# A routed expert layer: 23 tiles of 512 rows become 16 of 512 and 7 of 256

## The chip, the core and the metric

The kernel runs on one core of a Trainium2 chip. A core has five engines that run side by side, each with its own queue of instructions: TensorE (PE: matmuls and their weight loads, PEld), VectorE (DVE), ScalarE (ACT), GpSimd (POOL) and SyncE (SP, which here only issues DMA transfers). Semaphores order them. The metric is the device time of one execution, in microseconds (us).

## What is computed

Two residual blocks over 8 batches of 512 tokens with 128 features: an attention-like block, then a mixture of 8 experts. The change concerns the second one. Cut to that:

```python
logits = xf @ Wg.T + bg                       # 4096 tokens, 8 experts
tp, ti = top_k(softmax(logits), 2)            # two experts for each token
tp = tp / (sum(tp) + 1e-8)
h = gelu(einsum('td,efd->tef', xf, W1) + b1)  # 128 -> 512, exact gelu
y = einsum('tef,edf->ted', h, W2) + b2        # 512 -> 128
out = einsum('ted,te->td', y, w)              # weighted by the two gates
x = x + gb * out
```

Each token needs only its two experts, so there are 8192 (token, expert) pairs to compute.

## The kernel before

The kernel has three stages. In the first (to about 130 us) it runs the attention block and the router batch by batch; VectorE, ScalarE and PE follow an order written out by hand. In it the expert weights are split into a high and a low part and stored in HBM (`w_split`, about 1 MB for each expert). GpSimd scatters each token's row twice into per-expert lists in HBM (`lists`, L374), with its gate and its destination beside it. A list ends at a row count that is known only on the chip, so `tables()` on VectorE works out, for each of 23 tiles, which expert it belongs to and at which list row it starts (`TAB`). 23 is the number that always suffices: 8192 / 512 = 16, plus 7 for the parts left over. Tiles beyond the need read a null list, and padding rows have a destination out of bounds, so that nothing is written for them.

The second stage is the expert loop, one tile of 512 rows after another:

- SP loads the tile's 512 rows (`tile_rows`, L287, 264 KB, ring of 5 buffers) and its expert's weights (`tile_weights`, L279, 1028 KB, ring of 3). `tile_rows(s)` first waits until the scatter of tile s-5 has landed, because its buffer also holds that scatter's destinations; `tile_weights(s)` waits until VectorE has added the bias of tile s-3. Both stand in one queue, rows first.
- PE transposes the rows (`transpose_rows`, L740) while it works on the tile before; VectorE splits them into high and low parts (L1384, L1386).
- For each of 4 chunks of 128 hidden features: three matmuls of 512 columns (`first_product`, L903 to L905), two Gelu passes on ScalarE (L580, L581), a subtraction on VectorE (`hidden_lo`, L1395), and three more matmuls (`second_product`, L916 to L919), which run three chunks behind.
- VectorE adds the bias (`results`, L1403), PE transposes back (`transpose_results`, L740 on another buffer), VectorE multiplies by the gates (`gated_rows`, L1413), and GpSimd scatters the tile's rows to `parts` in HBM with four indirect DMAs of 128 rows (`tile_results`, L383).

Within tile s, PE's order is: first product of chunk 0, transposes of the rows of tile s+1, second product of an earlier chunk, and so on; at chunk 3 it transposes the results of tile s-1. VectorE does the split of tile s+1 after chunk 0, the bias of tile s-1 after chunk 1, its gating after chunk 3. PE starts with 140 warm-up matmuls (`keep_busy`, L725) while it waits for the lists.

In the third stage `parts` is read back (L313), the two expert results of each token are added, scaled and added to the residual, and the output is stored.

The constants that the change touches are `TILES = 2 * TOKENS // TOK + E - 1` (23), `TOK = 512`, `NJ = 4` blocks of 128 rows in a tile.

Of the kernel before, what the change touches and what calls it, by code (L numbers as in the profile page):

```python
# [35 lines left out]

COLS = NB * NJ
# [4 lines left out]
TILES = 2 * TOKENS // TOK + E - 1  # L42
# [8 lines left out]
def adaln_block(nc, x, wqv, wo, bqv, bo, gb, wg, bg, w12, b1, b2, c_t, wmod, mod_dram, w_dram, out):  # L51
    with ExitStack() as ctx:
# [50 lines left out]
        SIDX = sb("SIDX", [P, 2, TILES])  # L103

# [13 lines left out]
        CNT = sb("CNT", [P, 4, E])  # L118
# [104 lines left out]
        def list_tile(row):  # L223
            return lists[ds(row, TOK), :].rearrange("(p q) d -> p (q d)", q=NJ)
# [6 lines left out]
        def _(sp):  # L231
# [42 lines left out]
            def tile_weights(s):  # L274

                if s >= WRING:
                    sp.wait_ge(s_ye, s - WRING + 1)
                e = sp.value_load(TAB[0:1, 1, s:s + 1], min_val=0, max_val=E - 1)
# [31 lines left out]
            for k in range(YRING):  # L310
                sp.wait_ge(sc_y[k], 16 * NJ * ((TILES - 1 - k) // YRING + 1))
# [9 lines left out]
        def _(pool):  # L321
# [15 lines left out]
            def routing_constants():  # L337
# [9 lines left out]
                for k in range(2):  # L347
# [5 lines left out]
                pl.iota(STEP[:], [[TOK, E]], base=0, channel_multiplier=0,  # L353
                        allow_small_or_imprecise_dtypes=True).then_inc(s_rc1, 1)
                pl.iota(SIDX[:, 0, :], [[1, TILES]], base=0, channel_multiplier=0,
                        allow_small_or_imprecise_dtypes=True).then_inc(s_rc1, 1)
                pl.iota(SIDX[:, 1, :], [[TOK, TILES]], base=0, channel_multiplier=0,
                        allow_small_or_imprecise_dtypes=True).then_inc(s_rc1, 1)

            def batch_routed(b):  # L360

                if b == 0:
                    pool.wait_ge(s_rc1, 8)
                pool.wait_ge(s_xn3, b + 1)
                pool.wait_ge(s_pos, b + 1)
# [99 lines left out]
        def _(act):  # L465
# [104 lines left out]
            def gelus(s):  # L570
                for n in range(CH):
# [8 lines left out]
                    nc.scalar.activation(HF[:, slot, :], bank[slot][:], ACT.Gelu, bias=bias)  # L580
                    nc.scalar.activation(HH[:, slot, :], bank[slot][:], ACT.Gelu, bias=bias).then_inc(s_gelu, 1)  # L581
# [136 lines left out]
        def _(pe):  # L718
# [19 lines left out]
            def transposes(dst, src):  # L738
                for j in range(NJ):
                    last = nc.tensor.transpose(tok(dst, j), src(j), IDENT[:])  # L740
                return last
# [144 lines left out]
            def transpose_rows(s):  # L886

                pe.wait_ge(ld_xi[s % XRING], 16 * (s // XRING + 1))
                if s > 0:
                    pe.wait_ge(s_xl, s)  # L890
                transposes(bank[6], lambda q: XI[:, s % XRING, q * ROW:q * ROW + P]).then_inc(s_xt, 1)

            def first_product(s, n):
# [9 lines left out]
                mm(bank[g % RING][:], hi, XH[:, s % 2, :], start=True, stop=False)  # L903
                mm(bank[g % RING][:], hi, XL[:, s % 2, :], start=False, stop=False)  # L904
                mm(bank[g % RING][:], lo, XH[:, s % 2, :], start=False, stop=True).then_inc(s_pre, 1)  # L905

            def second_product(s, n):

                g = s * CH + n
                y = bank[4 + s % 2]  # L910
# [5 lines left out]
                mm(y[:], hi, HH[:, g % RING, :], start=(n == 0), stop=False)  # L916
                mm(y[:], lo, HH[:, g % RING, :], start=False, stop=False)  # L917
                pe.wait_ge(s_hl, g + 1)
                mm(y[:], hi, HL[:, g % RING, :], start=False, stop=(n == CH - 1)).then_inc(s_used, 1)  # L919

            def transpose_results(s):
# [4 lines left out]
                transposes(bank[7], lambda q: tok(YT[:, s % 2, :], q)).then_inc(s_yt, 1)  # L926
# [110 lines left out]
        def _(dve):  # L1037
# [74 lines left out]
            def routing_constants():  # L1112
# [9 lines left out]
                for e in range(E):  # L1122
                    last = v.memset(EROW[:, :, e:e + 1], float(LIST * e))
# [128 lines left out]
            def tables():  # L1252

                count, tiles, last_tile, weight = (CNT[:, k, :] for k in range(4))
                linked = [0]

                def link(ins):
# [5 lines left out]
                dve.wait_ge(s_rc1, 8)  # L1263
# [4 lines left out]
                link(v.tensor_tensor(TW[:, 0:E, :], NTOT.unsqueeze(2).to_broadcast([P, E, E]),  # L1268
                                     STEP[:].unsqueeze(1).to_broadcast([P, E, E]), ALU.is_gt))
                link(v.tensor_reduce(tiles, TW[:, 0:E, :], AX.X, ALU.add))  # L1270
                v.tensor_scalar(weight, tiles, -float(TOK), float(LIST), ALU.mult, ALU.add)
                link(v.tensor_tensor(TW[:, 0:E, :], tiles.unsqueeze(1).to_broadcast([P, E, E]), TRI8[:], ALU.mult))
                link(v.tensor_reduce(last_tile, TW[:, 0:E, :], AX.X, ALU.add))

                link(v.tensor_tensor(TW[:], last_tile.unsqueeze(1).to_broadcast([P, TILES, E]),
                                     SIDX[:, 0, :].unsqueeze(2).to_broadcast([P, TILES, E]), ALU.is_le))
                link(v.tensor_reduce(TS[:, 0, :], TW[:], AX.X, ALU.add))
                v.tensor_scalar(TAB[:, 1, :], TS[:, 0, :], float(E - 1), None, ALU.min)
                link(v.tensor_tensor(TW[:], TW[:], weight.unsqueeze(1).to_broadcast([P, TILES, E]), ALU.mult))
                link(v.tensor_reduce(TS[:, 1, :], TW[:], AX.X, ALU.add))  # L1280
                link(v.tensor_tensor(TS[:, 2, :], TS[:, 1, :], SIDX[:, 1, :], ALU.add))
                v.tensor_scalar(TAB[:, 0, :], TS[:, 2, :], float(NULL), None, ALU.min).then_inc(s_tab, 1)
# [96 lines left out]
            def rows_split(s):  # L1379
# [4 lines left out]
                v.tensor_copy(XH[:, s % 2, :], bank[6][:]).then_inc(s_xh, 1)  # L1384
                dve.wait_ge(s_xh, s + 1)
                v.tensor_tensor(XL[:, s % 2, :], bank[6][:], XH[:, s % 2, :].bitcast(F32),  # L1386
                                ALU.subtract).then_inc(s_xl, 1)

            def hidden_lo(g):

                slot = g % RING
# [3 lines left out]
                v.tensor_tensor(HL[:, slot, :], HF[:, slot, :], HH[:, slot, :].bitcast(F32),  # L1395
                                ALU.subtract).then_inc(s_hl, 1)

            def results(s):
# [4 lines left out]
                v.tensor_scalar(YT[:, s % 2, :], bank[4 + s % 2][:],  # L1403
# [3 lines left out]
            def gated_rows(s):  # L1407

                dve.wait_ge(s_yt, s + 1)
                if s >= YRING:  # L1410
                    dve.wait_ge(sc_y[s % YRING], 16 * NJ * (s // YRING))
                gate = XI[:, s % XRING, :].rearrange("p (q c) -> p q c", c=ROW)[:, :, P + 1:P + 2]
                v.tensor_tensor(YS[:, s % YRING, :, :], per_token(bank[7][:]), gate.to_broadcast([P, NJ, P]),  # L1413
                                ALU.mult).then_inc(s_ys, 1)
# [289 lines left out]
```

## Time and profile before

| what | us |
|---|---|
| median of 3 runs | 367.98 (367.42 to 370.57) |
| the profiled execution | 366.93 |
| its span, first to last instruction | 365.2 |
| PE busy in the span | 278.2 (76%) |
| DVE busy | 259.6 (71%) |
| ACT busy | 212.4 (58%) |
| POOL busy | 160.7 (44%) |

The profile is one execution. Busy time is the time in which an engine worked on instructions of the program; ends of matmuls are modelled. A timeline row gives start and duration in us, engine, line, operation, output and inputs, and in brackets how long the engine had been idle and what released it. SPq rows are the issue of a transfer, not the transfer. The granted clock is TensorE's, as a share of 2.4 GHz. DMA shares are of 16 DMA engines.

### The profile page before, as it was taken

Reading aid. Unit: us, or ns where it says so; the run is one execution under the profiler, and the core shown is the slowest. Engines: PE = TensorE matmul, PEld = TensorE weight load, DVE = VectorE, ACT = ScalarE, POOL = GpSimd, SP = SyncE. Lnnn points to the kernel's source line nnn. Section 1 sums busy time; section 2 is a strip of 40 time slices with the busy share of each in tenths; the row PEclk is TensorE's granted clock in tenths of the full one; section 3 lists DMA queues with packets and bytes.
Section 4 is the critical chain, followed back from the end, with each engine's and each line's share of the span. In section 5 each row is a group of like instructions: output and inputs, shape, how many; then the busy total and the mean of one; then the engine's idle time right before and its main releaser. Section 6 shows DMA issues by size and latency. Waiting matters only on the chain.

```text
span 365.2 us, 5542 instructions
## 1 busy us (share of the span) xinstructions
PE 278.2 (76%) x1546; PEld 219.8 (60%) x1546; DVE 259.6 (71%) x782; ACT 212.4 (58%) x411; POOL 160.7 (44%) x181
## 2 busy tenths in 40 slices
PE   6579999999675404978999799899999998994000
PEld 3368889797474302856777577676676776772000
DVE  2978989999989596014777668677777776673097
ACT  3478999879576400006776667666776776680000
POOL 4000000773777777700265646556545564566300
PEclk9959999999885555996999999999999999998555
DMA  7699256550175358154457665666656757700395
GB/s 225 202 359 265 87 193 230 190 173 31 48 242 170 139 190 271 54 185 174 138 162 210 195 251 190 218 219 206 226 183 226 256 164 218 254 31 1 121 374 194
DMA packets 30964, 68.13 MB, mean 187 GB/s; under 512 B 6758, under 2 KB 11134, under 8 KB 27862
## 3 DMA queue, kind: packets, MB, share of 16 engines
q1 hardware_dynamic: 25056, 59.14, 48.6%
q0 software_dynamic: 4992, 8.54, 6.9%
q8 instruction: 12, 0.20, 0.2%
q10 hardware_dynamic: 886, 0.10, 0.2%
q14 instruction: 18, 0.15, 0.1%
HBM read 46.26 MB, written 23.33 MB: 191 GB/s over the span
## 4 chain that ended last, share of the span: by engine, by line
PE 24%; DMA 20%; DVE 19%; issue 13%; ACT 11%; POOL 9%; SPq 2%; POOLq 1%; DVEq 0%; ACTq 0%
DMA parts<-V,WORK 9%; DMA WORK<-lists 6%; PE bank L740 5%; POOL lists L374 5%; DMA WORK<-w 4%; POOL parts L383 4%; PE bank L916 2%; PE bank L919 2%; DVE ARENA L1403 2%; PE bank L917 2%; ACT XS L557 2%; ACT V L499 2%; PE bank L905 2%; PE bank L904 2%; PE bank L903 2%
## 5 line engine op out<-in xcount | busy, mean ns | idle before, releaser
L383 POOL DMA_INDIRECT parts<-V,WORK x92 | 91.9, 999 | 94.0 <-DVE V L1413 72.4
L580 ACT ACTIVATE ARENA<-bank,WB 128x512 f32<-128x512 f32 x92 | 63.4, 689 | 86.1 <-PE bank L905 80.3
L374 POOL DMA_INDIRECT lists<-XS,POS x64 | 64.9, 1015 | 85.7 <-issue 83.4
L1395 DVE TENSOR_TENSOR HL<-ARENA,HH 128x512 fp32r<-128x512 f32 x92 | 63.3, 688 | 46.0 <-ACT HH L581 46.0
L581 ACT ACTIVATE HH<-bank,WB 128x512 fp32r<-128x512 f32 x92 | 62.6, 681 | 0.0
L916 PE MATMUL bank<-HH,WB 128*128 128x512 f32 x92 | 40.2, 437 | 0.0
L903 PE MATMUL bank<-XH,WB 128*128 128x512 f32 x92 | 37.2, 405 | 1.6 <-DVE XL L1386 1.6
L904 PE MATMUL bank<-XL,WB 128*128 128x512 f32 x92 | 37.0, 403 | 0.0
L905 PE MATMUL bank<-XH,WB 128*128 128x512 f32 x92 | 37.0, 402 | 0.0
L919 PE MATMUL bank<-HL,WB 128*128 128x512 f32 x92 | 36.4, 395 | 0.0
L917 PE MATMUL bank<-HH,WB 128*128 128x512 f32 x92 | 36.3, 395 | 0.0
L725 PE MATMUL bank<-IDENT 128*128 128x256 bf16 x152 | 20.5, 305 | 17.1 <-DMA lists<-XS,POS 14.2
L740 PE MATMUL bank<-IDENT,ARENA 128*128 128x128 f32 x156 | 26.2, 297 | 9.1 <-ACT ARENA L499 4.9
L740 PEld LDWEIGHTS bank<-IDENT,ARENA 128*128 128x128 f32 x156 | 18.8, 151 | 20.8 <-DVE ARENA L1403 14.1
L1384 DVE CAST XH<-bank 128x512 fp32r<-128x512 f32 x23 | 15.7, 684 | 20.1 <-PE bank L740 20.1
L725 PEld LDWEIGHTS bank<-IDENT 128*128 128x128 bf16 x152 | 16.4, 109 | 20.5 <-DMA lists<-XS,POS 14.3
L740 PE MATMUL bank<-IDENT,WORK 128*128 128x128 f32 x92 | 14.9, 286 | 8.8 <-DMA WORK<-lists 8.8
L903 PEld LDWEIGHTS bank<-XH,WB 128*128 128x128 f32 x92 | 17.8, 193 | 5.9 <-issue 1.8
L905 PEld LDWEIGHTS bank<-XH,WB 128*128 128x128 f32 x92 | 17.8, 193 | 4.2
L904 PEld LDWEIGHTS bank<-XL,WB 128*128 128x128 f32 x92 | 17.7, 193 | 4.1
L740 PEld LDWEIGHTS bank<-IDENT,WORK 128*128 128x128 f32 x92 | 10.9, 144 | 15.0 <-DMA WORK<-lists 13.3
L919 PEld LDWEIGHTS bank<-HL,WB 128*128 128x128 f32 x92 | 17.3, 188 | 4.2
(171 smaller groups left out, 537.2 us busy)
## 6 DMA issues: line engine op xcount, KB each, us to landing
WB<-w_split SPq DMA_DIRECT2D x23, 1028.0 KB, 5.6
w_split<-WORK SPq DMA_DIRECT2D x16, 512.0 KB, 3.2
WORK<-lists SPq DMA_DIRECT2D x23, 264.0 KB, 3.8
WORK<-w SPq DMA_DIRECT2D x16, 256.0 KB, 4.3
ARENA<-parts SPq DMA_DIRECT2D x8, 512.0 KB, 6.7
lists<-PAD SPq DMA_DIRECT2D x9, 264.0 KB, 2.8
ROWS<-mod_dram SPq DMA_DIRECT2D x1, 2240.0 KB, 10.8
X<-x SPq DMA_DIRECT2D x8, 256.0 KB, 5.4
```

The costliest lines, as they stand in the source:

```text
L374: pl.indirect_dma_start(lists, bass.IndirectOffsetOnAxis(POS[:, k, a:a + 1].bitcast(U32), 0), XS[:, k, a, :], None, bounds_check=NULL - 1, ...
L383: pl.indirect_dma_start(parts, bass.IndirectOffsetOnAxis(at, 0), YS[:, s % YRING, q, :], None, bounds_check=2 * TOKENS - 1, oob_is_err=Fal ...
L580: nc.scalar.activation(HF[:, slot, :], bank[slot][:], ACT.Gelu, bias=bias)
L581: nc.scalar.activation(HH[:, slot, :], bank[slot][:], ACT.Gelu, bias=bias).then_inc(s_gelu, 1)
L740: last = nc.tensor.transpose(tok(dst, j), src(j), IDENT[:])
L903: mm(bank[g % RING][:], hi, XH[:, s % 2, :], start=True, stop=False)
L904: mm(bank[g % RING][:], hi, XL[:, s % 2, :], start=False, stop=False)
L905: mm(bank[g % RING][:], lo, XH[:, s % 2, :], start=False, stop=True).then_inc(s_pre, 1)
L916: mm(y[:], hi, HH[:, g % RING, :], start=(n == 0), stop=False)
L917: mm(y[:], lo, HH[:, g % RING, :], start=False, stop=False)
L919: mm(y[:], hi, HL[:, g % RING, :], start=False, stop=(n == CH - 1)).then_inc(s_used, 1)
L1395: v.tensor_tensor(HL[:, slot, :], HF[:, slot, :], HH[:, slot, :].bitcast(F32), ALU.subtract).then_inc(s_hl, 1)
```

## The change

Of the 23 tiles 16 keep 512 rows and 7 get 256. `tables()` gives each expert its full tiles of 512 rows, then one more big tile to those with the largest remainders until 16 are given out, and covers what is left with tiles of 256 rows. Weights are loaded for each tile as before, 1 MB for a small one too. The tiles run in the order `ORDER`: two big ones, a small one, and so on; small ones stand at places 2, 5, 8, 11, 14, 17 and 22 (counted from 0). Rings, waits and the order on every engine stay. What belongs to a small tile has half the columns or blocks: its row load, transposes, splits, matmuls, Gelu passes, bias, gating, and two scatters instead of four. The wait counts of the scatters follow. `tables()` grows from 14 to 33 VectorE instructions, and there are two more index constants on GpSimd and eight small memsets on VectorE in the first stage.

```diff
-TILES = 2 * TOKENS // TOK + E - 1
+BIG, SMALL = 2 * TOKENS // TOK, E - 1
+TILES = BIG + SMALL
+HALF = TOK // 2
+ORDER = (0, 1, 16, 2, 3, 17, 4, 5, 18, 6, 7, 19, 8, 9, 20, 10, 11, 21, 12, 13, 14, 15, 22)
...
+        def blocks(s):
+            return NJ if ORDER[s] < BIG else NJ // 2
+        def width(s):
+            return blocks(s) * P
+        def scattered_rows(s):
+            return sum(16 * blocks(k) for k in range(s % YRING, s + 1, YRING))
...
             def tile_rows(s):
                 if s >= XRING:
-                    sp.wait_ge(sc_y[(s - XRING) % YRING], 16 * NJ * ((s - XRING) // YRING + 1))
-                row = sp.value_load(TAB[0:1, 0, s:s + 1], min_val=0, max_val=NULL)
-                sp.dma_start(XI[:, s % XRING, :], list_tile(row)).then_inc(ld_xi[s % XRING], 16)
+                    sp.wait_ge(sc_y[(s - XRING) % YRING], scattered_rows(s - XRING))
+                row = sp.value_load(TAB[0:1, 0, ORDER[s]:ORDER[s] + 1], min_val=0, max_val=NULL)
+                sp.dma_start(XI[:, s % XRING, 0:blocks(s) * ROW], list_tile(row, blocks(s))
+                             ).then_inc(ld_xi[s % XRING], 16)
...
-                for q in range(NJ):
+                for q in range(blocks(s)):
                     at = XI[:, s % XRING, q * ROW + P:q * ROW + P + 1].bitcast(U32)
...
-                    nc.scalar.activation(HF[:, slot, :], bank[slot][:], ACT.Gelu, bias=bias)
+                    nc.scalar.activation(HF[:, slot, 0:n_rows], bank[slot][:, 0:n_rows], ACT.Gelu, bias=bias)
...
-                mm(bank[g % RING][:], hi, XH[:, s % 2, :], start=True, stop=False)
+                dst, xh, xl = (t[:, 0:width(s)] for t in (bank[g % RING], XH[:, s % 2, :], XL[:, s % 2, :]))
+                mm(dst, hi, xh, start=True, stop=False)
...
-                v.tensor_tensor(HL[:, slot, :], HF[:, slot, :], HH[:, slot, :].bitcast(F32),
+                v.tensor_tensor(HL[:, slot, 0:n_rows], HF[:, slot, 0:n_rows], HH[:, slot, 0:n_rows].bitcast(F32),
...
             def tables():
...
+                link(v.scalar_tensor_tensor(out=over, in0=rest, scalar=0.0, in1=RANK[:], op0=ALU.is_gt, op1=ALU.add))
+                v.tensor_reduce(TS[:, 0, 0:1], full, AX.X, ALU.add)
+                link(v.scalar_tensor_tensor(out=rank, in0=rest, scalar=float(HALF), in1=over, op0=ALU.is_gt, op1=ALU.add))
+                link(v.tensor_tensor(TW[:, 0:E, :], square(rank), rank.unsqueeze(2).to_broadcast([P, E, E]), ALU.is_ge))
+                link(v.tensor_reduce(over, TW[:, 0:E, :], AX.X, ALU.add))
+                link(v.tensor_scalar(over, over, TS[:, 0, 0:1], float(BIG), ALU.add, ALU.is_le))
+                link(v.tensor_tensor(big, full, over, ALU.add))
...
```

## Rows read from the trace of the kernel before

**Rows 1.** Engines by stretch, the expert loop: us, PE, PEld, DVE, ACT, POOL busy, clock, DMA, GB/s

```profile
175.00:335.00 160.00, 147.72 (x697) 112.72 (x695) 114.26 (x174) 109.32 (x173) 87.04 (x87) 1.00 0.58 191
```

**Rows 2.** PE's waits in the loop: us in total, times, longest us

```profile
PE bank L740 <- DMA WORK<-lists: 6.3, 8, 2.3
PE bank L740 <- DVE ARENA L1403: 3.0, 15, 0.8
```

**Rows 3.** SP's queue from 155 to 345 us, its waits, same columns

```profile
SPq L286 <- DMA parts<-V,WORK: 58.9, 18, 6.2
```

**Rows 4.** Timeline of one round, tiles 10 to 13, all engines

```profile
230.90 0.66 PE L740 MATMUL bank<-IDENT,WORK 128*128 128x128 f32 x4 [0.91 <-DMA WORK<-lists]
...
237.10 0.39 PE L903 MATMUL bank<-XH,WB 128*128 128x512 f32 x1
237.33 0.39 PE L904 MATMUL bank<-XL,WB 128*128 128x512 f32 x1
...
241.94 0.75 DVE L1403 TENSOR_SCALAR ARENA<-bank,WB 128x512 f32<-128x512 f32 x1
...
243.10 1.03 POOL L383 DMA_INDIRECT parts<-V,WORK  x1 [0.30 <-issue]
243.43 0.34 SPq L279 DMA_DIRECT2D WB<-w_split  x1
243.94 0.39 PE L903 MATMUL bank<-XH,WB 128*128 128x512 f32 x1
...
249.20 0.34 SPq L287 DMA_DIRECT2D WORK<-lists  x1
...
252.21 0.66 PE L740 MATMUL bank<-IDENT,WORK 128*128 128x128 f32 x4 [0.59 <-DMA WORK<-lists]
```

**Rows 5.** Timeline, PE: transposes of the rows of tiles 5 and 20

```profile
192.99 0.66 PE L740 MATMUL bank<-IDENT,WORK 128*128 128x128 f32 x4 [0.23 <-DMA WORK<-lists]
...
302.36 0.66 PE L740 MATMUL bank<-IDENT,WORK 128*128 128x128 f32 x4 [0.43 <-DMA WORK<-lists]
```

**Rows 6.** Timeline, two scatters' last issue, weight load and freed row load

```profile
256.64 0.97 POOL L383 DMA_INDIRECT parts<-V,WORK  x1 [0.30 <-issue]
257.89 0.34 SPq L279 DMA_DIRECT2D WB<-w_split  x1
260.65 0.34 SPq L287 DMA_DIRECT2D WORK<-lists  x1
...
272.29 0.34 SPq L279 DMA_DIRECT2D WB<-w_split  x1
272.45 0.97 POOL L383 DMA_INDIRECT parts<-V,WORK  x1 [0.30 <-issue]
...
278.39 0.34 SPq L287 DMA_DIRECT2D WORK<-lists  x1
```

**Rows 7.** 256-column work: warm-up matmuls (timeline), then groups with mean ns

```profile
142.39 17.72 PE L725 MATMUL bank<-IDENT 128*128 128x256 bf16 x140 [14.22 <-DMA lists<-XS,POS]
...
L557 ACT ACTIVATE XS<-V,NMR,RSTD 128x256 f32<-128x256 f32 x32 | 16.5, 587 | 1.6 <-DVE NMR L1069 1.6
...
L1170 DVE TENSOR_TENSOR AHEAD<-Z 128x256 f32<-128x256 f32 x8 | 3.3, 416 | 0.0
```

**Rows 8.** Timeline: padding stores, end of the tables, first split of the loop

```profile
130.61 8.71 SPq L292 DMA_DIRECT2D lists<-PAD  x8
...
132.31 0.18 DVE L1282 TENSOR_SCALAR TAB<-TS 128x23 int32<-128x23 f32 x1
...
161.16 0.69 DVE L1384 CAST XH<-bank 128x512 fp32r<-128x512 f32 x1 [18.00 <-PE bank L740]
```

**Rows 9.** Timeline, the loop's end: tile 21's gating, first load of parts

```profile
330.05 0.68 DVE L1413 TENSOR_TENSOR V<-bank,WORK 128x512 f32<-128x512 f32 x1
...
342.57 2.43 SPq L313 DMA_DIRECT2D ARENA<-parts  x5
```

**Rows 10.** Engines by stretch, columns as in rows 1: the loop's first microseconds

```profile
166.00:168.00 2.00, 2.00 (x7) 1.73 (x7) 1.00 (x2) 0.00 (x0) 0.00 (x0) 0.50 0.99 388
```

More of the change, by code:

```diff
@@ L736, in _, with transposes @@
             pe.wait_ge(s_modt, 1)
-            def transposes(dst, src):
-                for j in range(NJ):
+            def transposes(dst, src, count=NJ):
+                for j in range(count):
                     last = nc.tensor.transpose(tok(dst, j), src(j), IDENT[:])
@@ L925, in transpose_results @@
                     pe.wait_ge(s_ys, s)
[L926 removed]
+                transposes(bank[7], lambda q: tok(YT[:, s % 2, :], q), blocks(s)).then_inc(s_yt, 1)
             residual_in(0)
@@ L1252, in tables @@
             def tables():
-                count, tiles, last_tile, weight = (CNT[:, k, :] for k in range(4))
+                (count, full, rest, over, rank, last_big, weight, rest2, some, small, last_small, step, after, big
+                 ) = (CNT[:, k, :] for k in range(14))
                 linked = [0]
@@ L1266, in tables @@
                 v.tensor_copy(CNTI[:], count).then_inc(s_cnt, 1)
[L1268 to L1272, printed above, removed]
@@ L1273, in tables @@
-                link(v.tensor_reduce(last_tile, TW[:, 0:E, :], AX.X, ALU.add))
-                link(v.tensor_tensor(TW[:], last_tile.unsqueeze(1).to_broadcast([P, TILES, E]),
-                                     SIDX[:, 0, :].unsqueeze(2).to_broadcast([P, TILES, E]), ALU.is_le))
+                link(v.tensor_tensor(TW[:, 0:E, :], NTOT.unsqueeze(2).to_broadcast([P, E, E]), square(STEP[:]), ALU.is_ge))
+                link(v.tensor_reduce(full, TW[:, 0:E, :], AX.X, ALU.add))
+                link(v.scalar_tensor_tensor(out=rest, in0=full, scalar=-float(TOK), in1=NTOT, op0=ALU.mult, op1=ALU.add))
@@ new lines, in tables @@
+                link(v.tensor_scalar(over, over, TS[:, 0, 0:1], float(BIG), ALU.add, ALU.is_le))
+                link(v.tensor_tensor(big, full, over, ALU.add))
+                link(v.scalar_tensor_tensor(out=rest2, in0=over, scalar=-float(TOK), in1=rest, op0=ALU.mult, op1=ALU.add))
+                link(v.tensor_scalar(some, rest2, 0.0, None, ALU.is_gt))
+                link(v.scalar_tensor_tensor(out=small, in0=rest2, scalar=float(HALF), in1=some, op0=ALU.is_gt, op1=ALU.add))
+                v.tensor_scalar(weight, big, -float(TOK), float(LIST), ALU.mult, ALU.add)
@@ new lines, in tables @@
+                link(v.tensor_tensor(TW[:, 0:E, :], square(big), TRI8[:], ALU.mult))
+                v.tensor_tensor(TW[:, E:2 * E, :], square(small), TRI8[:], ALU.mult)
+                link(v.tensor_reduce(last_big, TW[:, 0:E, :], AX.X, ALU.add))
+                link(v.tensor_reduce(last_small, TW[:, E:2 * E, :], AX.X, ALU.add))
+                link(v.scalar_tensor_tensor(out=step, in0=small, scalar=-float(HALF), in1=weight, op0=ALU.mult, op1=ALU.add))
+                v.tensor_copy(after[:, E - 1:E], step[:, E - 1:E])
@@ new lines, in tables @@
+                link(v.scalar_tensor_tensor(out=after[:, 0:E - 1], in0=big[:, 1:E], scalar=float(TOK), in1=step[:, 0:E - 1],
+                                            op0=ALU.mult, op1=ALU.add))
+                for last_tile, at, n in ((last_big, 0, BIG), (last_small, BIG, SMALL)):
+                    ins = v.tensor_tensor(TW[:, at:at + n, :], last_tile.unsqueeze(1).to_broadcast([P, n, E]),
+                                          SIDX[:, 0, at:at + n].unsqueeze(2).to_broadcast([P, n, E]), ALU.is_le)
```

73 lines of the change are left out of this document (44 added, 29 removed).

## Prediction

> **What bounds the kernel now.** I read the stretch table first, then PE's and SP's waits, then the timeline of one round. Tiles are numbered by their place in the run, 0 to 22. The expert loop fills the span from about 175 to 335 us; TensorE is busy 147.7 of its 160 us at a granted clock of 1.00, VectorE 114, ScalarE 109, GpSimd 87 [rows 1]. That looks like a loop bound by matmuls, but a busy PE is partly modelled, and the waits tell more: eight times, 6.3 us in all, PE waits for a tile's rows to arrive from HBM [rows 2]. SP's queue shows why they are late: each of the 18 row loads from tile 5 on waits for the scatter of the tile five places earlier, 58.9 us in all [rows 3].
>
> One round of this chain stands in the timeline [rows 4]. Rows of tile 10 arrive and are transposed at 230.90. Tile 10's first matmul starts at 237.10 (+6.20: the rest of tile 9). VectorE adds tile 9's bias at 241.94 (+4.84), which frees tile 9's weight buffer; the weight load of tile 12 is issued at 243.43 (+1.49). The last scatter of tile 8 is issued from 243.10 to 244.13, 0.70 us inside that load, and the next row load (tile 13, waiting for that scatter) goes out only at 249.20, 5.77 us after the weight load. Its rows are transposed at 252.21 (+3.01). Sum 6.20 + 4.84 + 1.49 + 5.77 + 3.01 = 21.31 us for three tiles. Three tiles of PE work alone are 3 x (243.94 - 237.10) = 20.5 us [rows 4]. So the round is set by this chain, and PE has only 0.8 us to spare. From tile 5 (192.99) to tile 20 (302.36) five rounds took 109.4 us, 21.87 each [rows 5].
>
> The landing rule is the heart of it. A scatter that is fully issued before the weight load lands soon: tile 10's ended at 257.61, the load went at 257.89, and the freed row load left at 260.65, 3.04 us after the scatter's issue. One that reaches into the load lands about when the load does: tile 12's ended at 273.42, 1.13 us into the load issued at 272.29, and the row load left at 278.39, 6.10 us after the load [rows 6].
>
> **The change, part by part.** *Matmuls.* A small tile has the same 24 matmuls with 256 columns instead of 512. At 512 the pitch is 237.33 - 237.10 = 0.23 us [rows 4]. No row shows a 256-column fp32r matmul. The nearest is the warm-up: 140 matmuls of 256 columns, each with its own weight load, in 17.72 us, 0.127 each [rows 7]. Bounds: 0.116 (half) and 0.23 (no gain, if weight loads don't shrink). I take 0.127: 0.106 saved per matmul, 2.5 us per small tile. 
>
> *ScalarE and VectorE* run the same number of instructions at half length. Nearest rows: 0.59 us for 256 columns on ScalarE, with two pointer operands and an SBUF source, and 0.42 on VectorE [rows 7]. Eight Gelu passes are at most 4.7 us. VectorE's work during a small tile is partly that of its big neighbours: four small subtractions, two big row splits, one big bias, one big gating, 4 x 0.42 + 4 x 0.7 = 4.5 us. PE's time for the small tile is 24 matmuls of which nine belong to the big tile before it: 15 x 0.127 + 9 x 0.23 + about 1.2 of transposes = 5.2, and the bias of the big tile now comes late for its transposes: a wait of 0.2 us today (3.0 in 15 [rows 2]), some 0.6 more, since only a short product covers it. All three stay under the round below.
>
> *PE's share of a round* becomes 20.5 - 2.5 - 0.4 (two times two transposes at 0.09) + 0.6 = 18.2 us. If PE were the bound, this is what would be gained.
>
> *The chain's round.* I follow the one that ends in a small tile's rows, places 2, 5, 8, 11, 14, 17. First term, 6.20, loses 0.18 (two transposes): 6.02. Second term, 4.84, has three first products of the small tile, 9 x 0.106 shorter: 3.89. The issue of the weight load stays 1.49. Then the landing: the scatter is that of a big tile and still four instructions of 1.27 us, while the load now goes out 0.95 us sooner, so the scatter reaches about 0.70 + 0.95 = 1.65 us into it. Rows give 5.77 at 0.70 and 6.10 at 1.13; a straight line gives 6.5 at 1.65. I take 6.1, the longest overlap that a row shows, with 5.8 and 6.5 as bounds. Last, the rows: 264 KB took 3.01; half of it is bounded by 3.0 and 1.5, and I take 2.6, since the part that does not depend on bytes is not seen. Sum 6.02 + 3.89 + 1.49 + 6.1 + 2.6 = 20.1 us, bounds 18.7 and 20.9. It is longer than PE's 18.2, so most of what PE saves becomes a wait of about 1.9 us at each small tile's rows.
>
> *Queues passed.* Per round GpSimd issues 10 scatters instead of 12, 12.7 us of 20. SP's weight loads keep their number and their 1 MB; they merely come closer together.
>
> *Tables.* 33 VectorE instructions instead of 14. The nineteen more at 0.18 (the last one's row) to 0.42 us are 3.4 to 8 us, so the tables end at 136 to 140.5 instead of 132.49 [rows 7, 8]. SP issues padding stores until 139.32, and the first weights are not used before tile 0, so nothing waits; if that cover were gone, it would cost those microseconds once. VectorE's residual additions move back by as much, before an idle time of 18.0 us that ends at 161.16 [rows 8]. Eight memsets and two index fills go into constants: no row of mine; nothing to 8 x 0.18 = 1.4 us, I take nothing, VectorE and GpSimd being idle between their first pieces.
>
> *The tail.* The last tile is small: two scatters fewer, 2 x 1.27 = 2.55 us on GpSimd, which works without a break from tile 21's gating (330.05) to the end of scattering (342.57) [rows 9]. Before that, tile 22's 12 first-product matmuls and its shorter Gelu chain bring tile 21's gating forward by about 2.0 us (1.3 to 2.2).
>
> **The sum.** Tile 5's rows: -1.1 on PE (0.95 + 0.18, tile 2 being small), +0.4 for the longer overlap, -0.4 for the smaller row load: -1.1. Five rounds to tile 20: 5 x 20.1 + 0.4 (tile 20's rows are big) = 100.9 against 109.4: -8.5. Tiles 20 to 22: no change. Tail: -2.0 - 2.55. Together -14.1 us. The profiled execution took 366.93 us around its span of 365.2, so 352.8; the median, 367.98, is 0.3% higher, which gives 354.
>
> **Rivals.** *A. The round stays as long.* If the load's landing lengthens with the overlap and nothing comes of the smaller row load, the round is 20.9, and secondary waits like those that raised 21.3 to 21.9 before may bring it back to about 21.5. Then only start and tail remain: 354 + 5 x 1.4 = 361. For it: SP's waits are long already [rows 3]. Against: the two PE terms do shrink.
>
> *B. The scatter gets through.* If it lands some 3.04 us after its issue ends, whatever the load does [rows 6], the row load leaves 7.03 + 3.04 us after the tile's start (244.13 - 237.10 [rows 4], which the change leaves as it is), and the round is 6.02 + 10.07 + 2.6 = 18.7, about PE's 18.2. Then 354 - 5 x 1.4 = 347, or 344 with PE alone as the bound. The Trainium skill (DMA: Bandwidth & Descriptors, Queues, rings and completion order) says just this of two queues: each DMA engine takes packets from them in turn. By it a short scatter should not wait for a long load; this trace disagrees, at 6.10 us against 3.04 [rows 6].
>
> *C. Slower: the clock falls in the new waits.* In the loop's first microseconds, where PE had been waiting for its first rows, the granted clock was 0.50, which is 1.2 of 2.4 GHz [rows 10]; I take a matmul's pitch as doubled there, an estimate from the two levels. If each 1.9 us wait brought that for one big tile, its 24 matmuls would add 5.6 us, of which 1.9 fill the wait: 3.7 per round, 22 in six rounds, 376. It decides once four of six rounds are hit. Against: the longest wait in the loop was 2.3 us [rows 2], and the clock stayed at 1.00 [rows 1].
>
> **Chances.** The forecast (round 18.7 to 20.9, 347 to 358): 0.62. A, 358 to 363: 0.14. B, 342 to 347: 0.12. C: 0.05. Something not seen, either way: 0.07. The predicted time is the first case's, 354. The range 347 to 362 leaves out B, C and part of the rest, some 2 in 10. A measurement of this kernel can tell about 1% from no change. Faster by over 1% (under 364.3): 0.89; within 1%: 0.05; slower: 0.06.
>
> **What would show it.** In the changed kernel's timeline, the rows of places 5, 8, 11, 14, 17 should come about 20 us apart, and PE should wait for them about 2 us each: more waiting for rows than the 6.3 us of now. The row load after a big tile's scatter should leave about 6 us after a weight load. A 256-column matmul should have a pitch near 0.127, and GpSimd's end should lie 2.5 us closer to tile 21's gating. Wrong it would be if PE waited for weights instead, if the clock fell below 1.00 in the loop, or if rounds of 18 us showed that the scatter does not wait for the load.

## The result, and the profile after

| what | before, us | after, us |
|---|---|---|
| median (4 runs each, side by side) | 369.25 (367.42 to 370.57) | 354.26 (353.91 to 356.11) |
| the profiled execution | 366.93 | 354.28 |
| first row load to first load of `parts` | 157.61 to 342.57: 184.96 | 161.39 to 329.97: 168.58 |
| places 5 to 20, per round of three tiles | 21.87 | 19.87 |

The ratio on record is 0.964, 95% interval 0.960 to 0.969: faster by 3.6%. The two medians themselves stand at 0.959, 15.0 us apart. Ratios, here and below, are worked out without runs over 1.5% slower than the fastest of their kernel; medians have every run. The forecast was 354.0 (347 to 362).

Three lines of the page of the kernel after: the span, the engines' busy time, TensorE's granted clock in 40 slices.

```profile
span 352.5 us, 5487 instructions
...
PE 258.4 (73%) x1518; PEld 209.2 (59%) x1518; DVE 248.4 (70%) x809; ACT 199.1 (56%) x411; POOL 147.5 (42%) x169
...
PEclk9959999999956555599699999999999999999555
```

The expert loop of after by engine (columns as in rows 1), which answers to [rows 1]:

```profile
175.00:325.00 150.00, 128.57 (x687) 102.56 (x685) 102.15 (x178) 99.23 (x178) 75.84 (x75) 1.00 0.57 198
```

TensorE is busy 86% of the stretch, 92% before, and its clock stayed at 1.00 (2.4 GHz). What it waits for there (175 to 335 us), and what SP waits for (155 to 335 us), in after, which answer to [rows 2, 3]:

```profile
PE bank L763 <- DVE ARENA L1460: 9.6, 21, 0.9
PE bank L763 <- DMA WORK<-lists: 7.4, 6, 1.7
```

```profile
SPq L297 <- DVE ARENA L1460: 60.1, 14, 13.3
SPq L305 <- DMA parts<-V,WORK: 32.1, 11, 5.7
```

Line L763 is the transpose (L740 before), L1460 the bias (L1403), L297 the wait ahead of a weight load, L305 the one ahead of a row load. The wait for rows has become 7.4 us in six waits, all but one at a small tile, as forecast in kind but shorter: 0.83 to 1.68 us each, where the forecast had about 1.9. The wait for the late bias has tripled, from 3.0 us in 15 to 9.6 in 21.

One round of after, from the rows of place 8 to those of place 11 (timeline, all engines), answers to [rows 4]:

```profile
214.99 0.44 PE L763 MATMUL bank<-IDENT,WORK 128*128 128x128 f32 x2 [1.05 <-DMA WORK<-lists]
...
222.47 0.28 PE L927 MATMUL bank<-XH,WB 128*128 128x256 f32 x1
222.59 0.28 PE L928 MATMUL bank<-XL,WB 128*128 128x256 f32 x1
...
224.77 0.75 DVE L1460 TENSOR_SCALAR ARENA<-bank,WB 128x512 f32<-128x512 f32 x1 [0.23 <-PE bank L943]
225.57 0.66 PE L763 MATMUL bank<-IDENT,ARENA 128*128 128x128 f32 x4 [0.49 <-DVE ARENA L1460]
226.26 0.34 SPq L298 DMA_DIRECT2D WB<-w_split  x1
227.00 0.97 POOL L404 DMA_INDIRECT parts<-V,WORK  x1 [0.30 <-issue]
...
232.27 0.34 SPq L306 DMA_DIRECT2D WORK<-lists  x1
...
234.39 0.44 PE L763 MATMUL bank<-IDENT,WORK 128*128 128x128 f32 x2 [0.83 <-DMA WORK<-lists]
```

The chain is the one forecast: bias 9.78 us after the transposes, weight load 1.49 later, the last scatter of tile 6 issued until 227.97, 1.71 us into that load, the freed row load at 232.27 (226.26 + 6.01), its rows transposed 2.12 later: 19.40 us. Rounds from place 5 to place 20 took 19.62, 19.40, 20.24, 20.01 and 20.06.

The loop's end in after, which answers to [rows 9]:

```profile
319.28 0.68 DVE L1471 TENSOR_TENSOR V<-bank,WORK 128x512 f32<-128x512 f32 x1
...
329.97 4.00 SPq L333 DMA_DIRECT2D ARENA<-parts  x8
```

### The profile page after: what moved, and what is told of

Same layout as the page of the kernel before. It is cut to its first block, busy times and chain, and to the rows that moved or that the text cites. A ratio compares the mean times of both kernels' runs of the same rounds, so it can differ in the third digit from the quotient of the medians.

```text
span 352.5 us, 5487 instructions
## 1 busy us (share of the span) xinstructions
PE 258.4 (73%) x1518; PEld 209.2 (59%) x1518; DVE 248.4 (70%) x809; ACT 199.1 (56%) x411; POOL 147.5 (42%) x169
## 4 chain that ended last, share of the span: by engine, by line
PE 28%; DVE 21%; DMA 16%; issue 13%; ACT 9%; POOL 9%; SPq 2%; POOLq 1%; DVEq 0%; ACTq 0%
DMA parts<-V,WORK 7%; DMA WORK<-lists 6%; PE bank L763 5%; POOL lists L395 5%; POOL parts L404 3%; PE bank L943 3%; PE bank L941 3%; PE bank L940 3%; DVE ARENA L1460 3%; DVE ST L1082 2%; ACT XS L578 2%; PE bank L929 2%; PE bank L927 2%; PE bank L928 2%; ACT V L520 2%
## 5 line engine op out<-in xcount | busy, mean ns | idle before, releaser
L404 POOL DMA_INDIRECT parts<-V,WORK x78 | 78.8, 1010 | 90.8 <-DVE V L1471 71.6
L602 ACT ACTIVATE ARENA<-bank,WB 128x512 f32<-128x512 f32 (+1 forms) x92 | 57.5, 625 | 85.3 <-PE bank L929 83.1
L1452 DVE TENSOR_TENSOR HL<-ARENA,HH 128x512 fp32r<-128x512 f32 (+1 forms) x92 | 56.2, 610 | 44.6 <-ACT HH L603 42.6
L603 ACT ACTIVATE HH<-bank,WB 128x512 fp32r<-128x512 f32 (+1 forms) x92 | 57.0, 620 | 0.0
L940 PE MATMUL bank<-HH,WB 128*128 128x512 f32 (+1 forms) x92 | 36.7, 399 | 0.0
L763 PE MATMUL bank<-IDENT,ARENA 128*128 128x128 f32 x142 | 24.8, 300 | 15.5 <-DVE ARENA L1460 9.6
L927 PE MATMUL bank<-XH,WB 128*128 128x512 f32 (+1 forms) x92 | 33.9, 369 | 1.6 <-DVE XL L1443 1.6
L929 PE MATMUL bank<-XH,WB 128*128 128x512 f32 (+1 forms) x92 | 33.8, 367 | 0.0
L928 PE MATMUL bank<-XL,WB 128*128 128x512 f32 (+1 forms) x92 | 33.8, 367 | 0.0
L941 PE MATMUL bank<-HH,WB 128*128 128x512 f32 (+1 forms) x92 | 33.1, 360 | 0.0
L943 PE MATMUL bank<-HL,WB 128*128 128x512 f32 (+1 forms) x92 | 33.1, 359 | 0.0
L763 PEld LDWEIGHTS bank<-IDENT,ARENA 128*128 128x128 f32 x142 | 17.4, 153 | 25.5 <-DVE ARENA L1460 17.4
L748 PEld LDWEIGHTS bank<-IDENT 128*128 128x128 bf16 x152 | 16.4, 109 | 20.5 <-DMA lists<-XS,POS 14.5
L1441 DVE CAST XH<-bank 128x512 fp32r<-128x512 f32 (+1 forms) x23 | 13.9, 605 | 16.2 <-PE bank L763 16.1
L763 PE MATMUL bank<-IDENT,WORK 128*128 128x128 f32 x78 | 13.2, 286 | 10.3 <-DMA WORK<-lists 10.3
L927 PEld LDWEIGHTS bank<-XH,WB 128*128 128x128 f32 x92 | 17.7, 192 | 4.9 <-issue 1.8
L928 PEld LDWEIGHTS bank<-XL,WB 128*128 128x128 f32 x92 | 17.7, 192 | 3.0
L929 PEld LDWEIGHTS bank<-XH,WB 128*128 128x128 f32 x92 | 17.7, 192 | 2.9
L940 PEld LDWEIGHTS bank<-HH,WB 128*128 128x128 f32 x92 | 17.5, 190 | 1.4
```

The costliest lines, as they stand in the source:

```text
L404: pl.indirect_dma_start(parts, bass.IndirectOffsetOnAxis(at, 0), YS[:, s % YRING, q, :], None, bounds_check=2 * TOKENS - 1, oob_is_err=Fal ...
L602: nc.scalar.activation(HF[:, slot, 0:n_rows], bank[slot][:, 0:n_rows], ACT.Gelu, bias=bias)
L603: nc.scalar.activation(HH[:, slot, 0:n_rows], bank[slot][:, 0:n_rows], ACT.Gelu, bias=bias).then_inc(s_gelu, 1)
L927: mm(dst, hi, xh, start=True, stop=False)
L928: mm(dst, hi, xl, start=False, stop=False)
L929: mm(dst, lo, xh, start=False, stop=True).then_inc(s_pre, 1)
```

## The experiments

"The loop" below is the time from the first row load to the first load of `parts` in the profiled execution, which leaves out the first stage (its length varies by some 4 us, see the last section). Ratios are those on record, to the kernel before on the same chip.

| kernel | median, us | ratio (95%) | loop, us | per round, places 5 to 20 |
|---|---|---|---|---|
| before | 369.25 | 1 | 184.96 | 21.87 |
| after | 354.26 | 0.964 (0.960 to 0.969) | 168.58 | 19.87 |
| b_ring7 | 361.11 | 0.985 (0.975 to 0.995) | 175.80 | 20.46 |
| a_ring7 | 344.30 | 0.938 (0.929 to 0.948) | 160.15 | 18.34 |
| a_halfweights | 347.53 | 0.942 (0.929 to 0.955) | 161.59 | 18.68 |
| a_fullrows | 357.01 | 0.973 (0.964 to 0.983) | 171.20 | 20.25 |
| b_stage1 | 366.99 | 0.997 (0.994 to 1.001) | 183.80 | 21.55 |
| b_pehalf | 368.32 | 0.994 (0.989 to 0.998) | 182.14 | 21.71 |
| a_biglast | 353.48 | 0.960 (0.956 to 0.964) | 169.69 | 19.79 |
| b_ring7_swap | 353.08 | 0.959 (0.954 to 0.964) | 168.83 | 19.34 |
| a_ring7_swap | 335.41 | 0.917 (0.909 to 0.924) | 150.70 | 17.07 |
| a_swap | 358.37 | 0.973 (0.964 to 0.982) | 174.98 | 21.14 |

### Take the chain away: seven row buffers

With seven buffers a row load waits for a scatter two tiles older, which has landed long before. The buffers move into a part of SBUF that is free in the loop. `b_ring7` is the kernel before with this edit, `a_ring7` the one after.

```diff
-XRING = 5
+XRING = 7
-        XI = WORK[:, 0:XRING * NJ * ROW].rearrange("p (i n) -> p i n", i=XRING)
+        XI = ARENA[:, 2 * G * TOK:2 * G * TOK + XRING * NJ * ROW].rearrange("p (i n) -> p i n", i=XRING)
```

> The kernel before with seven row buffers. Theory: its round falls from 21.9 us to PE's 20.5, in all some 7 to 8 us, about 361 where the kernel before takes 368 to 369. With a_ring7 it gives what the change is worth when no tile waits for its rows: 7 small tiles at 2 to 2.5 us and the tail, 14 to 17 us. Rival (the round is bound by matmuls): the same time as before.

> The changed kernel with seven row buffers instead of five (they lie in a part of SBUF that is free by then), so that a row load waits for the scatter of the tile seven places earlier. Theory (the chain scatter, row load, transposes sets the round, 19.9 us in the changed kernel): PE no longer waits for rows, and a round is what PE and ScalarE need, 18.2 to 18.7 us, which over five rounds and the first one gives 345 to 348 us. Rival 1 (the round is set by the matmuls or Gelus already): nothing moves, 354. Rival 2 (the weight loads are next, they wait for the bias three tiles earlier): PE waits for weights instead and the time stays over 351.

Measured: 361.11, as expected, and 344.30, just under the 345 to 348 expected. No wait for rows is left in either. PE's waits in the loop of `a_ring7` (175 to 320 us):

```profile
PE bank L763 <- DVE ARENA L1460: 10.3, 21, 0.9
```

So the scatter chain did bound both kernels: without it the loop is 9.2 us shorter before, 8.4 after. And TensorE's own round, which the prediction put at 20.5 before and 18.2 after, shows itself as 20.46 and 18.34. `a_ring7_b` repeated `a_ring7` on another chip:

> The kernel after with seven row buffers once more, beside the one with the transposes moved: 344 us again (343 to 345.5).

It took 344.50 us.

### Is it the weight load that holds the scatter? Half the weights

From the fourth tile on, only the high part of each tile's weights is loaded (512 KB instead of 1 MB); the low part stays that of an earlier tile, so a part of the computation is left out.

```diff
+                nw = WROW if s < WRING else 2 * TOK
-                sp.dma_start(WB[:, s % WRING, :].bitcast(F32),
-                             w_split[ds(e, 1), :, :].rearrange("o p c -> p (o c)")).then_inc(ld_wt[s % WRING], 16)
+                sp.dma_start(WB[:, s % WRING, 0:nw].bitcast(F32),
+                             w_split[ds(e, 1), :, 0:nw].rearrange("o p c -> p (o c)")).then_inc(ld_wt[s % WRING], 16)
```

> The changed kernel, but from tile 3 on only the high half of each tile's weights is loaded, 512 KB instead of 1028 KB (the other half keeps an earlier tile's, so it computes something else with the same instructions). Theory (a scatter that reaches into a weight load lands with the load): the load is over in about 3 to 4 us instead of 6, the freed row load leaves 4.5 to 5 us after the weight load instead of 6.2, and the round falls by 1 to 1.5 us, 347 to 350 in all. Rival (the scatter's landing has its own length, whatever the load does): 354 within 1 us, and the distance from the scatter's last issue to the row load stays near 4.6 us.

Measured: 347.53 us. The scatter of tile 3 and the row load that it frees, first in after, then with half the weights (timelines; weight load, last issue of the scatter, row load):

```profile
206.96 0.35 SPq L298 DMA_DIRECT2D WB<-w_split  x1
207.42 0.97 POOL L404 DMA_INDIRECT parts<-V,WORK  x1 [0.30 <-DVE V L1471]
...
212.88 0.34 SPq L306 DMA_DIRECT2D WORK<-lists  x1
```

```profile
205.83 0.35 SPq L299 DMA_DIRECT2D WB<-w_split  x1
206.22 0.97 POOL L405 DMA_INDIRECT parts<-V,WORK  x1 [0.31 <-issue]
...
210.36 0.34 SPq L307 DMA_DIRECT2D WORK<-lists  x1
```

Both scatters end some 1.4 us into the load. The row load leaves 5.92 us after a load of 1 MB, and 4.53 us after one of 512 KB. How long the load itself takes, from issue to landing, first in after, then here (a view by source line):

```profile
DMA to landing us min/median/max: 4.8/5.2/8.5
```

```profile
DMA to landing us min/median/max: 3.6/3.8/6.3
```

In both kernels this row load leaves some 0.7 us after the median landing (5.92 - 5.2, 4.53 - 3.8). Over the six such row loads of places 5 to 20 the distance is 5.92 to 6.78 us in after and 4.53 to 5.09 here, on average 1.4 less, as much as the load's own landing is earlier. So it is the load, and its bytes, that the scatter waits for. The Trainium skill (DMA: Bandwidth & Descriptors, Queues, rings and completion order) has each DMA engine take whole packets from its queues in turn, which the prediction read as a way past the load for a short scatter; these two runs speak against that reading, as [rows 6] did. The same section lets a transfer's semaphore write land only after every earlier write of its DMA engine, across queues, and with that they agree. Whether it is this, or the scatter's own data that wait their turn, no run here tells.

### The row load's own term: 264 KB for every tile

Small tiles load the same two blocks twice, so that 264 KB move as before.

```diff
+                if blocks(s) == NJ:
+                    sp.dma_start(XI[:, s % XRING, :], list_tile(row)).then_inc(ld_xi[s % XRING], 16)
+                else:
+                    sp.dma_start(XI[:, s % XRING, :].rearrange("p (t c) -> p t c", t=2),
+                                 list_tile(row, 2).unsqueeze(1).to_broadcast([P, 2, 2 * ROW])
+                                 ).then_inc(ld_xi[s % XRING], 16)
```

> The changed kernel, but a small tile's row load moves 264 KB like a big one's (its 132 KB twice into the two halves of its buffer). Theory (the rows' own flight, 2.13 us for 132 KB and 3.0 for 264 KB, is a term of the chain): the round grows by about 0.8 us, five times, 357 to 359. Rival (that flight is hidden): 354.

Measured: 357.01 us, the loop 2.6 us longer than in after. The ratios alone can't tell the two apart (0.964 to 0.983 against 0.960 to 0.969). One small tile's row load and the transposes that wait for it, in `a_fullrows`:

```profile
213.50 0.39 SPq L309 DMA_DIRECT2D WORK<-lists  x1
...
216.20 0.44 PE L767 MATMUL bank<-IDENT,WORK 128*128 128x128 f32 x2 [1.49 <-DMA WORK<-lists]
```

2.70 us, against 2.12 in after, and a round of 20.25 against 19.87: the smaller row load is worth 0.4 to 0.6 us a round, less than the 0.8 expected, and lies on the chain.

### The additions to the first stage alone

The kernel before with a table chain longer by nineteen VectorE instructions, the small memsets and the index fills, and nothing else of the change.

```diff
+                link(v.tensor_tensor(IDLE[:, 0, :], last_tile, RANK[:], ALU.add))
+                for k in range(18):
+                    link(v.tensor_tensor(IDLE[:, (k + 1) % 2, :], IDLE[:, k % 2, :], RANK[:], ALU.add))
```

> The kernel before, 23 tiles of 512, with only what the change adds ahead of the expert loop: eight memsets and nineteen small linked instructions in the tables on VectorE, two more index fills on GpSimd. In the changed kernel's profile the first rows of the loop were transposed at 164.21 us instead of 160.46. Theory (that is not the change's doing: TensorE's clock stayed at the lower level near 100 us in that execution): the same time as the kernel before, and a start of the loop at 160.5 or 164.2 that does not follow the change. Rival (the additions push the first stage back): 3 to 4 us slower than the kernel before in every run.

Measured: 366.99 over 12 runs beside 368.68 over 23. The added chain and the loop's first row load, in `b_stage1`:

```profile
130.98 3.61 DVE L1280 TENSOR_TENSOR IDLE<-IDLE,RANK 128x8 f32<-128x8 f32 x18
...
157.90 0.36 SPq L289 DMA_DIRECT2D WORK<-lists  x1
```

The load leaves at 157.90, at 157.61 before. Nothing waits for the tables.

### Only the matmuls shorter

The kernel before, with the matmuls of the seven places cut to 256 columns and everything else (rows, Gelu passes, VectorE, scatters) at 512; half of those tiles' results is left out.

```diff
+            def cols(s):
+                return TOK // 2 if s in (2, 5, 8, 11, 14, 17, 22) else TOK
-                mm(bank[g % RING][:], hi, XH[:, s % 2, :], start=True, stop=False)
+                c = cols(s)
+                mm(bank[g % RING][:, 0:c], hi, XH[:, s % 2, 0:c], start=True, stop=False)
```

> The kernel before, with the matmuls of the tiles at places 2, 5, 8, 11, 14, 17 and 22 at 256 of their 512 columns; everything else (row loads, splits, Gelus, scatters) is that of 512, so half of those tiles' results is left out. Theory: the chain sets the round; the PE terms lose 0.95 us, the longer overlap of scatter and weight load gives 0.3 to 0.5 back, so the round is about 21.0 instead of 21.9 us: 3 to 5 us faster in all, 363 to 366. Rival (PE bound): seven times 2.5 us and so 350 to 352.

Measured: 368.32 over 10 runs, which spread from 363.46 to 370.97. The ratio, 0.994 (0.989 to 0.998), is a gain of 1 to 4 us, and the profiled loop is 2.8 us shorter: at or under the low end of the 3 to 5 us expected. The rival's 350 to 352 is out. In the timeline (last matmul of a short tile's first product, the bias of the tile before, the transposes that want it, the weight load that waits for it):

```profile
203.33 0.28 PE L909 MATMUL bank<-XH,WB 128*128 128x256 f32 x1
203.93 0.75 DVE L1408 TENSOR_SCALAR ARENA<-bank,WB 128x512 f32<-128x512 f32 x1
204.73 0.66 PE L740 MATMUL bank<-IDENT,ARENA 128*128 128x128 f32 x4 [1.11 <-DVE ARENA L1408]
...
205.77 0.35 SPq L279 DMA_DIRECT2D WB<-w_split  x1
```

TensorE ends its short product early and then stands 1.11 us, because VectorE, still with work of full length, adds the bias late. From the rows' transposes (193.32) to the bias are 10.61 us, hardly less than the 11.04 before [rows 4]. So the expectation missed in its first term: shorter matmuls alone bring the bias forward by 0.4 us, and only with the shorter work on ScalarE and VectorE by the 1.3 us of after (9.78).

One of the five rounds has another reason besides: PE's longest wait for rows, and the clock behind it (columns as in rows 1).

```profile
215.38 0.77 PE L740 MATMUL bank<-IDENT,WORK 128*128 128x128 f32 x4 [2.10 <-DMA WORK<-lists]
```

```profile
217.00:219.00 2.00, 2.00 (x7) 1.52 (x6) 0.60 (x1) 0.25 (x1) 1.46 (x2) 0.50 0.83 323
```

TensorE went on at 0.50, which is the prediction's rival C, and this round took 22.78 us. The other four took 21.04 to 22.06, 21.44 on average, where 21.0 was expected.

### The small tile last, or before

The last small tile moves from place 22 to place 20, so that the loop ends with a big one.

```diff
-ORDER = (0, 1, 16, 2, 3, 17, 4, 5, 18, 6, 7, 19, 8, 9, 20, 10, 11, 21, 12, 13, 14, 15, 22)
+ORDER = (0, 1, 16, 2, 3, 17, 4, 5, 18, 6, 7, 19, 8, 9, 20, 10, 11, 21, 12, 13, 22, 14, 15)
```

> The changed kernel with the last small tile run at place 20 instead of 22, so that the last tile has 512 rows. Theory (GpSimd works through the last two tiles' scatters without a break, so a small last tile saves two issues of 1.27 us): 2 to 3 us slower, 356 to 357.5; GpSimd's end lies 12.5 us after tile 21's gating again. Rival (the tail is bound by something else): 354.

Measured: 353.48 us, not slower; the expectation missed. From tile 20's transposes to the load of `parts` are 37.30 us instead of 35.27, 2.0 more, and tile 21's gating stands 12.59 us before that load, as expected. But the loop is only 1.1 us longer in all, less than a difference of medians can tell: 0.5 us were gained up to tile 5, where the two kernels are alike, and 0.4 in the five rounds, the last of which now ends in a small tile's rows (19.38 instead of 20.06).

### The late bias: transposes of the result moved

With the rows there early, PE's largest wait is for the bias (10.3 us in `a_ring7`). The edit puts three matmuls between the first product and the transposes that want the bias: behind the second product of chunk 0 of the next tile (the expectation words the place badly).

```diff
-                    if n == 3 and s >= 1:
-                        transpose_results(s - 1)
                     if g >= LAG:
                         second_product((g - LAG) // CH, (g - LAG) % CH)
+                    if n == 3 and s >= 1:
+                        transpose_results(s - 1)
```

> The kernel after with seven row buffers, and on TensorE the transposes of the tile before's result moved one place later, behind the first half of the second product's third part, so that matmuls stand between the last product and the first transpose that wants the bias. Theory (with the rows there early, TensorE's next loss is the bias that VectorE adds late: 10.3 us over 21 waits in the profile with seven buffers): those waits shrink below 3 us, and the time falls 3 to 6 us below the same kernel without the move, to 338 to 341 us. Rival (TensorE would only wait elsewhere, for VectorE's and ScalarE's work or for the weights, which come later because the transposes free their place later): within 1 us of it, about 344.

> The kernel before with seven row buffers and the same move of the transposes. Theory (the late bias comes with the small tiles: with 23 big ones TensorE waits only 1.3 us for it): no change against seven buffers alone, 359.5 to 361.5 us. Rival (the move helps whatever the tiles, since VectorE gets its order loosened): 352 to 355.

> The kernel after with its five row buffers, and only TensorE's transposes of the result of tile s-1 moved behind the second product of chunk 0 of tile s (three matmuls later). Theory (with five buffers the chain over the scatter sets the rounds, and TensorE's 9.6 us of waits for the bias lie beside it, since the bias and not the transposes frees the weights; the gating and the scatter now come some 0.7 us later, so the scatter reaches further into the weight load): 352 to 356 us, no change, with the waits for the bias nearly gone and those for rows grown from 7.4 to about 12 us. Rival (the waits are on the path that sets the end): 345 to 348.

Measured: 335.41 (after, seven buffers), 353.08 (before, seven buffers), 358.37 (after, five buffers). The first gained 9 us, more than its own theory asked, and PE's waits for the bias fell from 10.3 to 1.4 us. In the second the rival held in size: 8 us gained with big tiles alone, where PE's waits for the bias counted 1.3 us in all. Where those 8 us lay shows in `b_ring7`: PE's matmuls, then the waits of PE and of its weight loads (175 to 310 us), then the same stretch by engine.

```profile
219.78 0.39 PE L904 MATMUL bank<-XL,WB 128*128 128x512 f32 x1
220.01 0.40 PE L905 MATMUL bank<-XH,WB 128*128 128x512 f32 x1
220.57 0.66 PE L740 MATMUL bank<-IDENT,ARENA 128*128 128x128 f32 x4 [0.16 <-DVE ARENA L1403]
```

```profile
PE bank L740 <- DVE ARENA L1403: 1.3, 8, 0.2
...
PEld bank L740 <- DVE ARENA L1403: 11.7, 20, 0.6
```

```profile
175.00:310.00 135.00, 131.99 (x635) 103.08 (x634) 102.90 (x159) 101.06 (x161) 76.04 (x76) 1.00 0.63 217
```

The same row in `b_ring7_swap`:

```profile
175.00:310.00 135.00, 135.00 (x669) 110.66 (x668) 108.16 (x168) 106.36 (x169) 84.71 (x79) 1.00 0.65 226
```

A matmul of 512 columns is drawn 0.40 us long, but the next one could start 0.23 after it. From 220.01 to 220.57 are 0.56 us, so the hole is 0.33, and only 0.16 of it is drawn as idle; a shorter one isn't drawn at all. 22 such holes are 7.3 us; the loop lost 6.97. The weight-load row shows them: 11.7 us of waits, none of which is left in `b_ring7_swap`, and 103.1 us busy that become 110.7 in the same stretch. The Trainium skill (Perfetto Trace Analysis, Identifying the Most-Contended Engine) says that TensorE is to be judged by its rate of computing and its weight loads, and not by its matmuls' busy share, and this trace agrees: a stretch 98% busy (132.0 of 135) had 5% to give (rounds of 20.46 us became 19.34).

In `a_ring7` the holes are larger: 1.02 us in the big tile after a small one (207.53 + 0.23 to 208.78), 0.33 in the next (214.60 + 0.23 to 215.16), and in the small tile 0.65 (220.18 + 0.12 to 220.95): 2.0 us per round. The first of them:

```profile
207.53 0.40 PE L929 MATMUL bank<-XH,WB 128*128 128x512 f32 x1
208.78 0.44 PE L763 MATMUL bank<-IDENT,ARENA 128*128 128x128 f32 x2 [0.85 <-DVE ARENA L1460]
```

`a_swap` shows the other side: with five buffers the same move gains nothing. PE's waits in its loop, and the timeline of one of them:

```profile
PE bank L763 <- DMA WORK<-lists: 13.9, 7, 2.7
PE bank L763 <- DVE ARENA L1460: 1.4, 6, 0.6
```

```profile
233.22 0.44 PE L763 MATMUL bank<-IDENT,WORK 128*128 128x128 f32 x2 [2.15 <-DMA WORK<-lists]
...
252.88 0.69 PE L763 MATMUL bank<-IDENT,WORK 128*128 128x128 f32 x2 [2.54 <-DMA WORK<-lists]
```

Most of the 8 us of waits for the bias turned into waits for rows (13.9 instead of 7.4): what PE saved, the chain kept, and this round took 19.66 us, as in after. The other four were longer (20.72, 21.76, 21.05 and 22.49), and there the prediction's rival C appeared. The clock around the waits in `a_swap` that ended at 190.74 and 252.88 (columns as in rows 1; the clock is the third number from the end):

```profile
190.00:192.00 2.00, 1.26 (x5) 1.07 (x6) 1.44 (x3) 0.40 (x1) 1.67 (x2) 0.77 0.70 166
192.00:194.00 2.00, 2.00 (x7) 1.52 (x6) 0.10 (x1) 0.25 (x1) 0.97 (x1) 0.50 0.98 411
...
254.00:256.00 2.00, 2.00 (x6) 1.52 (x6) 0.45 (x2) 0.00 (x0) 0.54 (x1) 0.52 0.95 386
```

After waits of 1.69 and 2.54 us TensorE went on at 0.50, which is 1.2 GHz, for some 3 us; its mean clock over 175 to 310 us is 0.92, and 1.00 in after. The time, 358.37, lies 2.4 us above what was expected; whether it is slower than after can't be told from these runs (0.964 to 0.982 against 0.960 to 0.969).

## Why the prediction was right, point by point

**What bounds the loop: right, and shown.** Taking the scatter's wait away shortens both loops by 8 to 9 us (`b_ring7`, `a_ring7`), and the wait is for the weight load's bytes (`a_halfweights`).

**The round, term by term.** PE's term was forecast at 6.02 + 3.89 = 9.91 and is 9.78; the issue of the weight load 1.49 and 1.49; the landing 6.1 and, over the six row loads of places 5 to 20, 6.24 (5.92 to 6.78); the rows 2.6 and 2.11 to 2.23 at a small tile, the one term clearly mis-sized (0.4 too long: bytes count for more of it than I took). Sum 20.1, measured 19.87. The overlap of scatter and load, 1.65 forecast, is 1.71. PE's term came out in size, but for a reason that was only partly right: I put its whole gain down to nine shorter matmuls, and by `b_pehalf` these alone give 0.4 us of it; the rest needs the shorter passes on ScalarE and VectorE, which the change brings too.

**PE's share: 18.2 forecast, 18.34 measured, by two errors that cancel.** The 256-column matmul costs some 0.116 us (222.47, 222.59 and 222.70 are starts of three in a row), half of 0.23, where I took 0.127 from the warm-up. The serial weight load of the Trainium skill's rule (TensorE: Matmul & The Clock Gate, The mechanism), by which the prediction estimated 0.16, does not show; the same section also lets a load into the background weight buffer run ahead of matmuls in flight, and that fits. The shorter matmuls save 24 x 0.114 = 2.7 us, not 2.5. Against it stands a second late bias that I hadn't seen: not only in the small tile (forecast 0.6 more; drawn 0.49, a hole of 0.65 instead of 0.33), but also in the big tile behind it, drawn 0.85, a hole of 1.02. VectorE there (in `a_ring7`) still has a big tile's split (207.04) and subtraction (207.65) ahead of the bias (208.25), while the small tile's last product starts at 206.95. Together 2.7 + 0.4 - 0.3 - 0.7 = 2.1, and 20.46 - 18.34 = 2.12.

**Tables and first stage: nothing, right.** The last table row is written at 139.6 (forecast 136 to 140.5), and `b_stage1` shows no cost.

**The sum.** Measured from each profile's first row load: to tile 5's transposes 33.98 us instead of 35.38 (-1.4, forecast -1.1); five rounds 99.33 instead of 109.37 (-10.0, forecast -8.5); from tile 20's transposes to the load of `parts` 35.27 instead of 40.21 (-4.9, forecast -4.55). That makes -16.4, against a forecast of -14.1; the medians differ by 15.0, and a ratio of 0.964 is some 13 us. The profiled execution shows only 12.65 of it, since its loop began 3.8 us later, which the change doesn't cause. So part of the closeness of 354.0 to 354.26 is luck: the sum was 1 to 2 us short, most of it in the row load, and the median before, 367.98 when the forecast was made, is 369.25 with one more run, which hides 1.3 us of that. In the tail the parts were shared out wrongly: tile 21's gating came 3.1 us earlier after tile 20's transposes (forecast 2.0), and from there to `parts` took 10.69 instead of 12.52 us, 1.8 less (forecast 2.55), because GpSimd was still busy with tile 20's scatter when the gating ended.

**The rivals.** A (round as long as before) is out: 19.87. B (the scatter gets through) is out: row loads left 5.9 to 6.8 us after a weight load. C (the clock falls) is out for this kernel, whose waits of 0.83 to 1.68 us left the clock at 1.00; but `a_swap`, with waits up to 2.7, ran into it in four of five rounds, and `b_pehalf` in one. Its chance of 0.05 was not too much.

**What the prediction had wrong without harm.** It read 3.0 us of PE's waits for the bias as their price [rows 2]. The true holes were about 0.33 in every tile, some 7 us, hidden in the drawn length of matmuls. The chain covered them, so the sum didn't need them. They are what the best version gets: `a_ring7_swap`, 335.41 us, 8.3% under the kernel before. There the change itself is worth 353.08 - 335.41 = 17.7 us (18.1 in the loops, 168.83 and 150.70).

## What to carry to other kernels

When a size falls, look for what keeps its full length in the chain that sets the rounds: here the 1 MB weight load and the scatter behind it, which two more buffers took out of the chain for another 8 to 9 us. Read TensorE's holes from the distance of starts and from its weight loads, not from drawn idle time. And try an edit with the next bound lifted too: moving the transposes gained 9 us with seven buffers and nothing with five.

## What the runs showed of the hardware that I had not expected

- The clock after short waits is not settled by their length. In after, a wait of 1.68 us (ended at 254.63) left it at 1.00, and so did one of 2.30 in the kernel before (ended at 209.27); in `a_swap` one of 1.69 us was followed by 0.50, and one of 2.15 (ended at 233.22) was not; in `b_pehalf` one of 2.10 was. What tells these apart stays open.
- The first stage varies by some 4 us between executions: the loop's first row load left between 157.6 and 161.9 us in the thirteen profiles, whatever the kernel. In all of them the difference goes with the clock at about 100 us: where it was 0.50 from 100 to 106 us (six profiles, of kernels with and without small tiles), the load left at 160.96 or later, and where it was up again by 102 us (seven), at 159.15 or earlier. First after, then before (columns as in rows 1):

```profile
100.00:102.00 2.00, 2.00 (x8) 1.42 (x7) 0.87 (x8) 0.54 (x3) 1.39 (x3) 0.50 0.11 36
```

```profile
100.00:102.00 2.00, 2.00 (x19) 2.00 (x19) 1.28 (x10) 1.07 (x4) 1.54 (x2) 1.00 0.21 68
```

In that execution of after the clock stayed at 0.50 until 106 us; why was not tried.
